# The FFN's down projection as seven half-size products

### Which function is being tuned?

```python
x = x + hgrn(layernorm(x))
gate = einsum('bsd,hd->bsh', layernorm(x), w_gate)
up = einsum('bsd,hd->bsh', layernorm(x), w_up)
x = x + einsum('bsh,dh->bsd', silu(gate) * up, w_down)
x = x + attention(layernorm(x))          # 16 heads, 4 key/value heads
x = x + top2_lora(layernorm(x))
```

### What does the change do?

The down projection becomes seven products of half-size quarters as well. The gated quarters are overwritten by four combinations T_1 to T_4 after they have been split, so seven pieces are split into high and low parts. The down weights are combined in the staging buffer as those of gate and up are. The seven results go to four banks, x is updated by quarters, and two sums kept in `down_t` are added to x by GpSimd. With that the order of work on ScalarE, VectorE and GpSimd changes. Beside what is shown, the first down weights' combination is placed around the start of the FFN, and the slots of the weights for attention move by 1024 columns.

```diff
@@ -72,6 +72,11 @@
 
 PRODUCTS = ((0, 1, 0), (3, 5, 1), (4, 4, 2), (5, 3, 3), (1, 2, 0), (6, 0, 1), (2, 6, 3))
 
+
+B11, B21, B22, T_1, T_3, T_2, T_4 = range(7)
+DOWN = ((0, B11, 0), (6, B22, 2), (3, T_1, 3), (5, T_3, 1), (1, B21, 0), (4, T_2, 2), (2, T_4, 1))
+LO_ORDER = {B11: 1, B22: 2, B21: 3, T_1: 4, T_3: 5, T_2: 6, T_4: 7}
+
 W_I, W_F, W_G, W_O = W_HGRN, W_HGRN + NC * P, W_HGRN + 2 * NC * P, W_HGRN + 3 * NC * D
 W_Q, W_KV, W_AO = 0, NC * D, NC * D + NC * 2 * HD
 W_BASE, W_LA, W_LB, W_RT = 0, NC * D, NC * D + NC * P, NC * D + NC * P + D
...
@@ -255,6 +263,11 @@
         gate_rcp, gate_val = sem("gate_rcp"), sem("gate_val")
         biased, stored = sem("biased"), sem("stored")
 
+
+        def x_quarter(b, out_half, row_half):
+
+            rows = x[:, (b * NT + 2 * row_half) * D:(b * NT + 2 * row_half + 2) * D].rearrange("p (m d) -> p m d", m=2)
+            return rows[:, :, out_half * HALF:(out_half + 1) * HALF]
 
         def fy_tiles(b):
 
@@ -544,8 +557,11 @@
                 i = 4 * q + r
                 if isinstance(i, int) and i == 0:
                     free = (((u_done, NC * B), (ms_out, B)),) + ((),) * 3
+                elif isinstance(i, int) and i == 1:
+                    free = tuple(((x_new, X_FFN - NT + k + 1),) for k in range(4))
                 else:
-                    free = tuple(((x_new, X_FFN + NT * (i - 2) + k + 1),) for k in range(4))
+                    free = (((x_new, X_FFN + NT * (i - 2) + 3),), ((x_new, X_FFN + NT * (i - 2) + 4),),
+                            ((down_sum, 2 * (i - 2) + 1),), ((down_sum, 2 * (i - 2) + 2),))
                 if isinstance(q, int) and q == 0:
                     pe.wait_ge(fy_flipped, 128 * (r + 1))
                 pe.wait_ge(w_lo, FIRST_FFN + 6 * q + 2)
@@ -559,12 +575,21 @@
 
             def down(q, r):
                 i = 4 * q + r
+                X, z = X_FFN + NT * i, FFN_BANKS[r % 2]
                 pe.wait_ge(w_lo, FIRST_FFN + 6 * q + 6)
-                pe.wait_ge(gated_lo, 4 * i + 4)
-                for t in range(NT):
-                    pe.wait_ge(up_sum, 5 * i + (3, 4, 4, 5)[t])
-                    back(FFN_BANKS[r % 2][t], t, gated_h, gated_l, ring(3 * q + 2), (0, 1, 2, 3), True, True,
-                         lambda c: (c // 2 * 2 + t // 2) * QUARTER + c % 2 * HALF - t // 2 * HALF).then_inc(out_ready, 1)
+                begun = {0: (up_sum, 5 * i + 3), 1: (up_sum, 5 * i + 4), 2: (up_sum, 5 * i + 1), 3: (up_sum, 5 * i + 5)}
+                again = {0: (down_kept, i + 1), 1: (x_new, X + 2), 2: (x_new, X + 1)}
+                for n, (j, g, k) in enumerate(DOWN):
+                    pe.wait_ge(gated_lo, 7 * i + LO_ORDER[g])
+                    first = k in begun
+                    pe.wait_ge(*(begun.pop(k) if first else again[k]))
+                    fresh, ends = first or k == 2, k >= 2 or not first
+                    for m in range(2):
+                        for c in range(2):
+                            wo, go = ring(3 * q + 2) + c * U_PART + j * HALF, g * QUARTER + c * HALF + m * P
+                            last = mm3(bank[z[k]][:, m * HALF:(m + 1) * HALF], cols(gated_h, go, P), cols(gated_l, go, P),
+                                       cols(w_h, wo, HALF), cols(w_l, wo, HALF), fresh and m == 0 and c == 0, ends and m == 1 and c == 1, True)
+                    last.then_inc(down_ready if n in (0, 2, 5) else out_ready, 1)
 
             def ffn_quarter(q):
...
-                sem_, count = {0: (up_sum, 5 * i + 3), 3: (up_fix, 4 * i + 2), 1: (up_fix, 4 * i + 3), 2: (up_fix, 4 * i + 4)}[n]
+                n, sem_, count = {B11: (0, up_sum, 5 * i + 3), B22: (3, up_fix, 4 * i + 2), B21: (2, up_fix, 4 * i + 4),
+                                  T_1: (0, gated_mix, 4 * i + 1), T_3: (1, gated_mix, 4 * i + 2),
+                                  T_2: (3, gated_mix, 4 * i + 3), T_4: (2, gated_mix, 4 * i + 4)}[g]
                 act.wait_ge(sem_, count)
-                nc.scalar.activation(gated_h[:, n * QUARTER:(n + 1) * QUARTER], gated[:, tile(r, n)], ACT.Copy).then_inc(gated_hi, 1)
+                nc.scalar.activation(cols(gated_h, g * QUARTER, QUARTER), gated[:, tile(r, n)], ACT.Copy).then_inc(gated_hi, 1)
+
+            def keep_down(q, r):
+                i = 4 * q + r
+                act.wait_ge(down_ready, 3 * i + 1)
+                need(act, down_fix, 3 * i)
+                nc.scalar.activation(down_t[:, 0:QUARTER], bank[FFN_BANKS[r % 2][0]][:, :], ACT.Copy, scale=1.0 / (S_G * S_W)).then_inc(down_kept, 1)
 
             def weights_early(q, r):
 
                 if r == 0:
-                    for c in range(2):
-                        split_hi(FIRST_FFN + 6 * q + 4 + c, ring(3 * q + 2) + c * CH_FFN, CH_FFN)
+                    mixed_hi(FIRST_FFN + 6 * q + 5, ring(3 * q + 2) + U_PART)
                 elif r == 3:
-                    weights(q, 2)
+                    weights(q, 2 if q_is(q, NQ - 1) else 3)
+
+            def weights_late(q, r):
+
+                if not q_is(q, NQ - 1):
+                    weights(q, (0, 1, 2, 4)[r])
+                elif r:
+                    weights(q, (0, 0, 1, 3)[r])
 
             def weights(q, n):
 
@@ -993,30 +1034,36 @@
                 for r in range(B):
                     nq, nr = (q, r + 1) if r < B - 1 else (q + 1, 0)
                     more = not (final and r == B - 1)
-                    begin = q_is(q, 0) and r == 0
-                    if not begin:
-                        weights_early(q, r)
                     keep_up(q, r, 0)
                     keep_up(q, r, 1)
                     if q_is(q, 0) and r < 2:
                         fy_hi_mixed(B - 1, r)
-                    hi(q, r, 0)
-                    hi(q, r, 3)
-                    hi(q, r, 1)
+                    hi(q, r, B11)
+                    hi(q, r, B22)
                     if more:
                         keep_gate(nq, nr, 0)
-                    hi(q, r, 2)
+                    hi(q, r, B21)
                     if more:
                         keep_gate(nq, nr, 1)
-                        silu(nq, nr)
+                    weights_early(q, r)
+                    hi(q, r, T_1)
+                    hi(q, r, T_3)
+                    if more:
+                        silu(nq, nr, (0,))
+                    hi(q, r, T_2)
+                    if more:
+                        silu(nq, nr, (3, 1))
+                    hi(q, r, T_4)
+                    if more:
+                        silu(nq, nr, (2,))
                     else:
                         rope_hi(0, 0, k_h[:, 0:L])
                         rope_hi(1, 1, q_h[:, 0:L])
-                    if begin:
+                    keep_down(q, r)
+                    if q_is(q, 0) and r == 0:
                         fy_row_pair(B - 1, 1)
                         fy_hi_rows(B - 1, 1)
-                    if r:
-                        weights(q, (0, 0, 1, 3)[r])
+                    weights_late(q, r)
                     if final and r:
                         ln_hi_part(N_ATT + r - 1, r - 1)
...
 
-            def lo(q, r, n):
-
-                dve.wait_ge(gated_hi, 4 * (4 * q + r) + (1, 3, 4, 2)[n])
-                nc.vector.tensor_tensor(gated_l[:, n * QUARTER:(n + 1) * QUARTER], gated[:, tile(r, n)],
-                                        gated_h[:, n * QUARTER:(n + 1) * QUARTER], ALU.subtract).then_inc(gated_lo, 1)
+            def lo(q, r, g):
+
+                dve.wait_ge(gated_hi, 7 * (4 * q + r) + LO_ORDER[g])
+                n = {B11: 0, B22: 3, B21: 2, T_1: 0, T_3: 1, T_2: 3, T_4: 2}[g]
+                nc.vector.tensor_tensor(cols(gated_l, g * QUARTER, QUARTER), gated[:, tile(r, n)], cols(gated_h, g * QUARTER, QUARTER),
+                                        ALU.subtract).then_inc(gated_lo, 1)
+
+            def down_add(q, r, k, out_half, row_half, count):
+
+                i = 4 * q + r
+                dve.wait_ge(out_ready, X_FFN + NT * i + count)
+                need(dve, down_fix, 3 * (i - 3))
+                xq = x_quarter(r, out_half, row_half)
+                nc.vector.scalar_tensor_tensor(out=xq, in0=pairs(bank[FFN_BANKS[r % 2][k]][:, :]), scalar=1.0 / (S_G * S_W), in1=xq,
+                                               op0=ALU.mult, op1=ALU.add).then_inc(x_new, 1)
+
+            def down_sums(q, r):
+
+                i, z = 4 * q + r, FFN_BANKS[r % 2]
+                t1, t3 = down_t[:, 0:QUARTER], down_t[:, QUARTER:2 * QUARTER]
+                dve.wait_ge(down_ready, 3 * i + 3)
+                dve.wait_ge(down_kept, i + 1)
+                nc.vector.scalar_tensor_tensor(out=t1, in0=bank[z[2]][:, :], scalar=1.0 / (S_G * S_W), in1=t1, op0=ALU.mult, op1=ALU.add).then_inc(down_sum, 1)
+                dve.wait_ge(down_sum, 2 * i + 1)
+                need(dve, down_fix, 3 * i)
+                nc.vector.scalar_tensor_tensor(out=t3, in0=bank[z[3]][:, :], scalar=1.0 / (S_G * S_W), in1=t1, op0=ALU.mult, op1=ALU.add).then_inc(down_sum, 1)
 
             def weights_early(q, r):
 
```

(148 more changed lines are left out.)

### Where does the old version spend its time?

One profiled execution on the slowest core, in us unless ns is written; L12 is line 12 of the kernel. 1 busy time (PEld: TensorE's weight loads), 2 busy tenths in 40 slices (PEclk: granted clock), 3 DMA queues, 4 the chain that ended last, 5 costly groups with the idle time before them and its releaser, 6 DMA issues.

```text
span 1436.1 us, 26662 instructions
## 1 busy us (share of the span) xinstructions
PE 1374.8 (96%) x10240; PEld 861.3 (60%) x10240; DVE 957.8 (67%) x1589; ACT 616.7 (43%) x1252; POOL 720.9 (50%) x598
## 2 busy tenths in 40 slices
PE   5999999999999999998889999999999999999889
PEld 2444447777777677765556565666666665665444
DVE  6798786565456455578678566666666666787684
ACT  5354544333233233243455554554545455545310
POOL 1355644342243233323567676767666666765440
PEclk9999999999999999999999999999999999999999
DMA  6233332111001001023466556556565656566622
GB/s 230 80 70 70 67 66 56 41 30 45 16 30 45 1 30 48 1 51 77 102 121 128 110 91 114 110 108 121 99 119 99 103 99 116 111 115 107 112 66 89
DMA packets 325867, 118.34 MB, mean 82 GB/s; under 512 B 314880, under 2 KB 314880, under 8 KB 325760
## 3 DMA queue, kind: packets, MB, share of 16 engines
q1 hardware_dynamic: 325760, 116.80, 39.6%
HBM read 34.97 MB, written 4.19 MB: 27 GB/s over the span
## 4 chain that ended last, share of the span: by engine, by line
PE 80%; DVE 9%; issue 3%; ACT 3%; POOL 2%; DMA 1%; SPq 1%; DVEq 0%; ACTq 0%; POOLq 0%
PE bank L424 26%; PE bank L425 26%; PE bank L426 26%; DVE sig_o L1295 1%; DMA stage<-w_in 1%; PE bank L596 1%; SPq L318 1%; DVE y_l L1192 1%; DVE u_l L1307 1%; DVE x L1261 1%; POOL p_hl L1863 1%; ACT y_h L840 1%; DVE w_l L1157 1%; ACT p_e L1046 1%; POOL sig_i L1767 1%
## 5 line engine op out<-in xcount | busy, mean ns | idle before, releaser
L424 PE MATMUL bank<-yT_h,w_h 128*128 128x512 f16 (+1 forms) x1040 | 343.1, 330 | 2.6 <-DVE xa L1671 1.5
L425 PE MATMUL bank<-yT_l,w_h 128*128 128x512 f16 (+1 forms) x1040 | 343.0, 330 | 0.0
L426 PE MATMUL bank<-yT_h,w_l 128*128 128x512 f16 (+1 forms) x1040 | 342.3, 329 | 0.0
L1863 POOL TENSOR_TENSOR p_hl<-p_e,p_hl 128x512 f16<-128x512 f32 (+1 forms) x128 | 177.2, 1406 | 160.3 <-ACT p_hl L1055 160.1
L1046 ACT ACTIVATE p_e<-bank,sneg 128x512 f32<-128x512 f32 (+3 forms) x256 | 131.2, 524 | 59.9 <-DVE sneg L1528 59.7
L1035 ACT ACTIVATE w_h<-r_cos 128x512 f16<-128x512 f32 (+1 forms) x80 | 50.4, 631 | 244.4 <-POOL r_cos L1843 244.4
L1261 DVE SCALAR_TENSOR_TENSOR x<-bank,x 128x512 f32<-128x512 f32 (+1 forms) x128 | 87.0, 687 | 100.4 <-PE bank L426 99.7
L426 PEld LDWEIGHTS bank<-yT_h,w_l 128*128 128x128 f16 x1040 | 102.5, 99 | 70.3 <-issue 3.9
L424 PEld LDWEIGHTS bank<-yT_h,w_h 128*128 128x128 f16 x1040 | 102.4, 98 | 65.7 <-issue 3.4
L425 PEld LDWEIGHTS bank<-yT_l,w_h 128*128 128x128 f16 x1040 | 102.4, 98 | 61.8 <-issue 2.8
L1849 POOL TENSOR_TENSOR w_l<-r_cos,w_h 128x512 f16<-128x512 f32 (+1 forms) x80 | 92.5, 1156 | 52.3 <-ACT w_h L1035 52.3
(11 more groups left out here) (171 smaller groups left out, 3405.9 us busy)
## 6 DMA issues: line engine op xcount, KB each, us to landing
stage<-w_in SPq DMA_DIRECT2D x20, 640.0 KB, 5.1
stage<-w_in SPq DMA_DIRECT2D x24, 512.0 KB, 3.7
stage<-w_in SPq DMA_DIRECT2D x5, 768.0 KB, 4.6
x<-x_in SPq DMA_DIRECT2D x3, 1024.0 KB, 9.0
out<-x SPq DMA_DIRECT2D x3, 1024.0 KB, 4.8
pT<-p_hl SPq DMA_TRANSPOSE x128, 3.7
x<-x_in SPq DMA_DIRECT2D x4, 256.0 KB, 3.7
aoT<-ao_hl SPq DMA_TRANSPOSE x64, 3.5
```

The lines of the kernel that those rows point to most:

```text
L424: nc.tensor.matmul(dst, ah, bh, start=first, stop=False, skip_group_check=shared)
L425: nc.tensor.matmul(dst, ah, bl, start=False, stop=False, skip_group_check=shared)
L426: return nc.tensor.matmul(dst, al, bh, start=False, stop=last, skip_group_check=shared)
L1863: nc.gpsimd.tensor_tensor(pair[:, :, 1, :], p_e[:, e + lo:e + hi].rearrange("p (k c) -> p k c", c=P), pair[:, :, 0, :], ALU.subtract).then ...
```

### How long did it take before?

| | before |
|---|---|
| time, median of 3 runs | 1429.11 us (1427.85 to 1430.53) |
| the profiled execution's own time | 1437.91 us |
| span of the profiled execution | 1436.1 us |
| TensorE matmul (PE) busy | 1374.8 us, 96% |
| VectorE (DVE) busy | 957.8 us, 67% |
| ScalarE (ACT) busy | 616.7 us, 43% |
| GpSimd (POOL) busy | 720.9 us, 50% |

### Did it help?

Change in run time: +2.9%.

| | before | after |
|---|---|---|
| time, median | 1429.82 us | 1472.49 us (1471.08 to 1475.67) |
| ratio to before | | 1.0291, 95% interval 1.0266 to 1.0315 |
| the profiled execution's own time | 1437.91 us | 1471.97 us |
| busy PE, DVE, ACT, POOL | 1375, 958, 617, 721 us | 1360, 1061, 656, 924 us |

The change makes the kernel 42.7 us slower. (The median of before is now of four executions, 1429.82 us in place of 1429.11.) The two profiled executions are 34.1 us apart, since that of before is 8.1 us above its median; all that follows locates those 34 us, and the other 8.6 us stay without a place.

A forecast was written before the change was run, and what follows sets the result against it. The prediction took TensorE as the bound where the change acts. From 1429.1 us it took 19.0 for matmuls, added 5 for waits and 7 for attention's later start: 1422.1 us, predicted as 1422, range 1411 to 1435.

The forecast's parts named there:

- The matmuls' gain: Down projection: 84 matmuls of 256 columns for 48 of 512 take 1.19 us less, 19.0 us over 16 iterations.
- 5 us for all waits in the FFN: Late products, gate banks and T pieces where GpSimd mixes after the fixes of x: 5 us of waits in all.
- GpSimd's added work: Per iteration, four subtractions and three fixes of x at 1.27 us each: 8.9 us on GpSimd.
- 7 us at the end: End of the FFN: attention starts 7 us later, behind VectorE's three more low parts, statistics and two updates of x.
- The strongest way to slower: GpSimd and VectorE slow each other, half the iterations wait 2 to 3 us, attention's start loses 12 us: 1434 us.

### Why was the prediction wrong: the gain was there, and the waits cost three to six times what was forecast?

**The matmuls' gain was right.** The forecast took 1.19 us per iteration for 84 matmuls of 256 columns in place of 48 of 512. Undisturbed iterations went from 28.7 to 27.5 us. It reckoned with 2.5 ns per matmul besides the columns, from the 28.70 us period. The Trainium skill ("TensorE: Matmul & The Clock Gate", section "Wait — 56ns, not 53.3ns?") gives the same fixed cost per matmul; the trace agrees: 252 matmuls of 256 columns at 109.2 ns are 27.5 us.

**Main cause: the work that came with the seven products made GpSimd's queue late, and behind it the queues of ScalarE and VectorE, and TensorE waited for them.** In the same 50 us stretch of the FFN GpSimd went from 18.1 to 37.6 us busy, and TensorE from 50.0 to 47.1. With the added elementwise work (the subtractions that form the T pieces, the high and low parts of three of these pieces, the additions to x and the mixes of the down weights) reduced to 16 columns, and matmuls, waits and order left as they are, the kernel took 1436.7 us instead of 1472.5: 35.8 us, over three quarters of the 43 us that the change lost. The T pieces with their high and low parts alone were worth 27.5 us, the three additions to x 18.4 us, the six mixes behind those additions 16.8 us (15.9 and 13.0 us for the last two by the ratios to the kernel before on the same chip). These don't add up, since each shortens the same waits. That GpSimd's queue is late, and not only the sum of work too large, is shown by the additions to x moved to VectorE with nothing left out: 10.4 us gained (9.3 by the ratios).

**The step that failed first: 5 us for all waits in the FFN.** It was 22.8 us, nearly all around the changes of quarter, and 7.5 us in the first interval between two down projections, 30 us together. For the changes of quarter the place and the mechanism were named rightly (GpSimd mixes weights behind the additions to x, so its products, the gate's banks and the T pieces come late); the first interval was not named. The sizes were not right: the sum of work was held against 50 us of room. GpSimd's added work was put at seven operations of 1.27 us, 8.9 us per iteration, without the mixes of the down weights; in the 50 us stretch it grew by 19.4 us, which is about 11 us per iteration (an estimate). The 1.27 us was one kind of operation: in the kernel before, two other kinds of the same size already took 1.63 and 1.64 us in the median. And behind a late start GpSimd has no slack: from 552.87 to 568.2 us it ran without a pause, and its operations cost up to 2.24 us. Low parts on VectorE cost 1182 ns in the mean instead of 961, the range being 674 to 1754.

The Trainium skill ("SBUF — State Buffer", section "Who interferes with whom") says that a VectorE instruction with two inputs in SBUF contends with a GpSimd instruction that reads SBUF. The trace agrees in kind: the first gated low part of that iteration took 0.68 us, and two that ran beside GpSimd's gate sum and last T piece took 3.42 us together. How much of the 35.8 us is this slowing and how much plain work was not separated. An estimate from the stretch without a pause: its nine operations of 128x512 took 14.7 us, and at 1.27 us each they would have taken 11.4, so the slowing is the smaller part on GpSimd.

**The second step that failed: 7 us at the end.** It was 21.5 us. The forecast had the layer norm's chain later by three low parts, the statistics and two updates, and this happened: attention's first maximum came 36.1 us behind the first rope operation on VectorE (690.85 to 726.90), against 29.1 before. (The 1.4 us for two updates of x stood in none of the rows it named; each takes 0.68 us in the trace.) It left out that TensorE would stop before this. Attention's third weight chunk is split behind the low part of the gated quarter B21, which waits for GpSimd; TensorE stood for 10.4 us, and resumed at half the clock (a 128x512 matmul every 0.43 us instead of 0.22, until 690 us). Splitting that chunk first gained 6.6 us (5.5 in the trace); a wait of 3.9 us stayed and one of 5.2 us came in the last down projection.

**What the order could and could not give.** With that chunk first, and the mixes ahead of the additions to x and the weight splits earlier as well, the same work took 1460.1 us, 5.8 us less than with the chunk first alone, where the theory that order was the cause wanted 13 to 15: the waits moved from the down projection into the gate, seven of them and 17.6 us together. There VectorE was late each time behind the weight split of 4.3 us that this order had put ahead of a low part. So it shows that this order fails, and not that every order does; the mixes first with the splits left in place was not run. Moving the additions to x to VectorE gained 10.4 us. Even with the added work reduced to 16 columns, 1436.7 us is not the 1411 us that the matmuls alone would give (1429.8 - 19.0). In the trace 14 us of this are at the end and 3 us in the first interval. With that reduced work, an order that took the layer norm ahead of the updates of x gained nothing (1436.7 us again): seven products in four banks need VectorE to empty two of them in the middle, and TensorE then waited 15.2 us for updates of x in the last three down projections.

**The strongest way to slower was named, but too small:** 1434 us, with GpSimd and VectorE slowing each other, waits of 2 to 3 us in half of the iterations and 12 us at the end. Its own terms give 1438 to 1446 us (1429.1 - 19.0 + 16 to 24 + 12). The waits it describes came, but gathered at the changes of quarter and the start, where an interval lost 5.8 to 7.5 us, and the end cost 21.5 us.

**Still open:** 8.6 of the 42.7 us lie outside what the two profiled executions differ by, and of the 26 us by which the kernel with the reduced work misses the matmuls' sum about 8 have no place either; both gaps have the size by which the profiled execution of before lies above its median. They go with the granted clock: in the other executions of the kernel before, those with a mean clock of 0.988 or 0.989 took 1424.7 to 1428.7 us and those with 0.982 took 1433.8 to 1436.8, and the profiled one, 1437.9 us, had 0.982. That the clock is the cause is not shown.

### What carries over to other kernels?

A scheme that saves matmuls pays with elementwise work; price that work where its queue is fullest, as a line of operations from the last input to the first use, and not as a share of busy time. If a GpSimd operation follows another without idle time in the iteration with the most to do, most of each further microsecond can reach TensorE: with 17 us of mixes left out at six places, the intervals of the FFN became 12.3 us shorter in the trace, and the kernel 13 to 17 us. Banks reused inside one product make the engine that empties them part of the path; whatever stands ahead of the emptying in its queue then stops TensorE.

### What did the runs show of the hardware beyond the forecast?

A GpSimd operation on two 128x512 float32 inputs took 1.27 us beside a VectorE that read PSUM, 2.24 us beside VectorE's weight and low-part operations on SBUF, and at most 2.33 us in the FFN; beside GpSimd, a low part of VectorE, which takes 0.67 us at least, took up to 1.76 us. Waiting for 10 us cost TensorE more than the wait: the granted clock was 0.51 in 680 to 690 us and 0.98 in 690 to 700, and the 36 matmuls of attention's first projections took 10.0 us, where 36 x 0.216 us at the full clock are 7.8.
